# The opening of a two-layer attention and feed-forward kernel, rearranged around the first value projections

## The diff under test

- The first context (c0) and the V weights (V0) are loaded and split in four feature chunks each, every chunk with a semaphore of its own, and TensorE makes the four V projections of the first context chunk by chunk into banks 4 to 7.
- The constant rows of `k_stack` and `q_stack` are written by GpSimd; before, DMAs spread them from a small tile.
- K and Q projections have three staging buffers in place of two.
- The memory of the network weights (`w12`) serves as two more slots for early loads (the third context and the Q weights).
- The low parts of the second and third contexts are made by VectorE; before, GpSimd made them. The K weights are split whole; before, their first 128 columns came first.
- The list of steps has a new order.

```diff
-    const load.c0 load.K0 load.x0 ctx.0 w.K0first w.K0 s.norm0.0 s.norm0.1 s.norm0.2 load.c1 load.Q0 n.norm0.0
-    s.norm0.3 load.c2 n.norm0.1 load.V0 n.norm0.2 ctx.1 n.norm0.3 K.0.0.0 K.0.1.0 X.0.0 X.0.1 X.0.2 X.0.3 load.a0
-    w.Q0 K.0.0.1 ctx.2 Q.0.0 load.a1 Q.0.1 K.0.0.2 M.0.0.0.0 abs.0 M.0.0.0.1 K.0.1.2 M.0.0.1.0 w.V0 M.0.1.0.1
...
+    const opening ctx.1 V.0.0.0 load.c1 load.K0 w.K0 load.x0 V.0.1.0 load.c2 s.norm0.0 V.0.2.0 n.norm0.0 load.a0
+    V.0.3.0 V.0.2.1 load.Q0 s.norm0.1 s.norm0.2 s.norm0.3 V.0.1.1 n.norm0.1 K.0.0.0 n.norm0.2 ctx.2 n.norm0.3
+    V.0.0.1 K.0.0.1 X.0.0 load.a1 w.Q0 V.0.3.1 K.0.1.0 abs.0 load.a3 X.0.1 K.0.2.1 X.0.2 X.0.3 K.0.0.2 Q.0.0
+    abs.1 K.0.1.2 Q.0.1 M.0.0.0.1 load.a2 M.0.0.1.0 M.0.0.3.0 K.0.2.2 load.a5 M.0.0.1.1 bias.0 M.0.0.3.1 K.0.1.1
...
 def pair_bank(st):
-    return 4 + PAIR.index(st) % 2
+    n = PAIR.index(st)
+    return 4 + (n if n < SC else n % 2)
...
-    slot_of = {"c0": "r0", "K0": "r1", "c1": "p0", "Q0": "p1", "c2": "r0", "V0": "r1"}
+    slot_of = {"c0": "r0", "V0": "r1", "c1": "p0", "K0": "p1", "c2": "m0", "Q0": "m1"}
...
+                if st[0] == "opening":
+                    for k in range(KC):
+                        sp.dma_start(chunked(slot("c0"))[:, k, :], source("c0")[:, k, :]).then_inc(c0_landed[k], 16)
+                        sp.dma_start(chunked(slot("V0"))[:, k, :], source("V0")[:, k, :]).then_inc(v0_landed[k], 16)
...
-                        for row in (97, 98):
-                            sp.dma_start(k_stack[row:row + 1, :, :].rearrange("o h (c t) -> o (h c) t", t=P),
-                                         row_const[:, 1:2, :].to_broadcast([1, H * NC * SC, P])).then_inc(rows_landed, 16)
...
+            def opening():
+                ws = W_SLOT["V0"]
+                for k in range(KC):
+                    after(pe, c0lo_made, k)
+                    after(pe, v0lo_made, k)
+                    for s in range(SC):
+                        dst, keys = bank[pair_bank(("V", 0, s, 0))], slice(P * s, P * s + P)
+                        nc.tensor.matmul(dst, ctx_hi[:, k, keys], w_hi[:, ws, k, :], start=(k == 0), stop=False)
+                        nc.tensor.matmul(dst, ctx_hi[:, k, keys], w_lo[:, ws, k, :], start=False, stop=False)
+                        mm = nc.tensor.matmul(dst, ctx_lo[:, k, keys], w_hi[:, ws, k, :], start=False, stop=(k == KC - 1))
+                        if k == KC - 1:
+                            mm.then_inc(pair_done.sem, 1)
...
-                pe.wait_ge(stack_landed[j % 2], 48 * (j // 2 + 1))
+                pe.wait_ge(stack_landed[j % STAGES], 48 * (j // STAGES + 1))
...
+                nc.gpsimd.memset(k_stack[96:99, :, :].bitcast(F32), MS_PAIR).then_inc(rows_made, 1)
+                nc.gpsimd.memset(q_stack[96:97, 0:H // 2, :].bitcast(F32), 0.0).then_inc(rows_made, 1)
...
-                elif st[0] == "ctx" and st[1] > 0:
-
-                    c = st[1]
-                    span = slice(S * c, S * c + S)
-                    after(pool, ctx_made, 0)
-                    after(pool, ctxhi_made, c)
-                    nc.gpsimd.tensor_tensor(ctx_lo[:, :, span], chunked(slot(f"c{c}")), ctx_hi[:, :, span], ALU.subtract)\
-                        .then_inc(ctx_made.sem, 1)
```

More of the change, by code:

```diff
@@ L15 @@
+import struct
 from contextlib import ExitStack
@@ L61 @@
 ROWS = ROWS_MAX + 2
+STAGES = 3
+MS_PAIR = struct.unpack("<f", struct.pack("<ee", -MS, -MS))[0]
+MASKED_PAIR = struct.unpack("<f", struct.pack("<ee", MASKED, MASKED))[0]
 class Count:
@@ L87 @@
 LAYER0_MAXIMA = """
-    const load.c0 load.K0 load.x0 ctx.0 w.K0first w.K0 s.norm0.0 s.norm0.1 s.norm0.2 load.c1 load.Q0 n.norm0.0
-    s.norm0.3 load.c2 n.norm0.1 load.V0 n.norm0.2 ctx.1 n.norm0.3 K.0.0.0 K.0.1.0 X.0.0 X.0.1 X.0.2 X.0.3 load.a0
-    w.Q0 K.0.0.1 ctx.2 Q.0.0 load.a1 Q.0.1 K.0.0.2 M.0.0.0.0 abs.0 M.0.0.0.1 K.0.1.2 M.0.0.1.0 w.V0 M.0.1.0.1
-    K.0.2.0 K.0.3.0 M.0.0.2.1 M.0.0.3.0 M.0.1.2.0 load.a3 K.0.1.1 M.0.0.1.1 Q.0.2 load.a2 M.0.0.2.0 M.0.0.3.1
-    rows.0.0 M.0.1.3.1 K.0.2.2 M.0.1.0.0 abs.1 Q.0.3 M.0.1.1.1 bias.0 abs.2 K.0.2.1 load.a4 M.0.1.2.1 M.0.1.1.0
@@ new lines @@
+    V.0.0.1 K.0.0.1 X.0.0 load.a1 w.Q0 V.0.3.1 K.0.1.0 abs.0 load.a3 X.0.1 K.0.2.1 X.0.2 X.0.3 K.0.0.2 Q.0.0
+    abs.1 K.0.1.2 Q.0.1 M.0.0.0.1 load.a2 M.0.0.1.0 M.0.0.3.0 K.0.2.2 load.a5 M.0.0.1.1 bias.0 M.0.0.3.1 K.0.1.1
+    M.0.1.3.0 M.0.1.0.1 M.0.1.3.1 K.0.2.0 load.a4 M.0.0.2.0 abs.2 M.0.0.2.1 Q.0.2 abs.3 M.0.0.0.0 M.0.1.2.0
+    M.0.1.0.0 rows.0.0 Q.0.3 M.0.1.1.1 M.0.1.2.1 load.a7 K.0.3.0 abs.4 M.0.1.1.0 rows.0.1 M.0.2.0.1 M.0.2.3.0
+    M.0.2.1.1 K.0.3.2 M.0.2.0.0 M.0.2.2.1 abs.5 load.a6 M.0.2.3.1 K.0.3.1 M.0.2.2.0 M.0.3.0.0 M.0.2.1.0 abs.6
@@ L97 @@
+    V.0.0.2 M.0.3.3.1 load.O0 M.0.3.2.0 M.0.3.0.1 M.0.3.3.0 M.0.3.2.1 M.0.3.1.0 M.0.3.1.1 abs.7 V.0.2.2 load.t0
 """
 LAYER0_ATTENTION = """
[L100 to L103, removed]
@@ L104 @@
-    W.0.3.3
+    S.0.0.0 load.x1 means w.O0 V.0.1.2 load.t1 tern.0 load.t2 V.0.3.2 rows.0.2 S.0.0.1 load.t3 W.0.0.0 maskrow
+    S.0.0.2 tern.1 load.t4 rows.0.3 W.0.0.1 S.0.0.3 W.0.0.2 S.0.1.0 tern.2 W.0.0.3 S.0.1.1 load.t5 W.0.1.0
+    S.0.1.2 W.0.1.1 tern.3 load.t6 S.0.1.3 load.t7 load.K1 W.0.1.2 S.0.2.0 tern.4 W.0.1.3 S.0.2.1 W.0.2.0 late.0
+    S.0.2.2 W.0.2.1 S.0.2.3 load.V1 W.0.2.2 tern.5 S.0.3.0 W.0.2.3 S.0.3.1 tern.6 W.0.3.0 S.0.3.2 W.0.3.1 S.0.3.3
+    W.0.3.2 tern.7 W.0.3.3
 """
 LAYER0_NET = """
-    O.0.0 late.0 w.K1 O.0.2 O.0.1 s.norm2.0 O.0.3 s.norm2.1 n.norm2.0 K.1.0.0 C.0.0 load.V1 n.norm2.1 s.norm2.2
@@ L109 @@
[L109 to L112, removed]
+    O.0.0 O.0.1 w.K1 s.norm2.0 O.0.2 O.0.3 mask s.norm2.1 n.norm2.0 K.1.0.1 n.norm2.1 C.0.0 K.1.2.1 s.norm2.2
@@ L113 @@
+    C.0.1 s.norm2.3 K.1.2.2 R.0.0 n.norm2.2 K.1.1.1 R.0.1 U.0.0 C.0.2 n.norm2.3 K.1.0.0 R.0.2 U.0.1 A.0.0 K.1.0.2
+    load.Q1 Z.0.0 C.0.3 A.0.1 K.1.1.0 U.0.2 b2 R.0.3 K.1.1.2 Z.0.1 G.0.0 U.0.3 A.0.2 s.norm1.0 Z.0.2 G.0.1 A.0.3
+    w.V1 Z.0.3 load.O1 n.norm1.0 s.norm1.1 K.1.3.1 K.1.3.0 G.0.2 s.norm1.2 n.norm1.1 G.0.3 s.norm1.3 n.norm1.2
+    w.Q1 n.norm1.3 K.1.2.0 K.1.3.2
 """
 LAYER1_MAXIMA = """
-    X.1.0 X.1.1 X.1.2 X.1.3 w.O1 V.1.1.0 Q.1.0 Q.1.3 V.1.0.0 M.1.0.0.0 M.1.0.2.0 M.1.0.0.1 Q.1.1 M.1.0.1.1
@@ L117 @@
[L117 to L120, removed]
+    X.1.0 X.1.1 X.1.2 bias.1 X.1.3 w.O1 V.1.1.0 Q.1.0 Q.1.1 Q.1.3 M.1.0.3.0 M.1.0.2.0 M.1.0.1.0 V.1.0.0 M.1.0.0.0
@@ L121 @@
+    M.1.0.2.1 M.1.0.1.1 Q.1.2 M.1.0.3.1 M.1.1.0.1 V.1.2.0 late.1 M.1.1.3.0 M.1.0.0.1 load.g0 M.1.1.3.1 rows.1.0
+    V.1.1.2 M.1.1.2.0 M.1.2.1.1 M.1.2.0.0 V.1.1.1 M.1.1.1.0 M.1.2.3.1 M.1.2.1.0 load.u0 V.1.0.2 M.1.1.0.0
+    M.1.1.1.1 M.1.1.2.1 rows.1.1 load.d0 V.1.3.0 M.1.2.2.1 M.1.3.2.0 M.1.2.0.1 V.1.0.1 M.1.2.3.0 M.1.3.2.1
+    M.1.2.2.0 V.1.3.1 M.1.3.3.1 M.1.3.1.0 rows.1.2 M.1.3.0.0 V.1.2.2 M.1.3.1.1 M.1.3.3.0 M.1.3.0.1 load.u1
+    V.1.2.1
 """
 LAYER1_ATTENTION = """
-    S.1.0.0 load.d0 V.1.2.1 S.1.0.1 W.1.0.0 rows.1.2 S.1.0.2 W.1.0.1 load.g1 S.1.0.3 W.1.0.2 S.1.1.0 W.1.0.3
@@ L125 @@
-    S.1.1.1 split.u0 load.u1 W.1.1.0 S.1.1.2 W.1.1.1 S.1.1.3 W.1.1.2 split.g0 rows.1.3 S.1.2.0 load.u2 W.1.1.3
-    S.1.2.1 W.1.2.0 S.1.2.2 W.1.2.1 S.1.2.3 W.1.2.2 split.u1 S.1.3.0 W.1.2.3 S.1.3.1 load.g2 split.g1 W.1.3.0
-    S.1.3.2 W.1.3.1 S.1.3.3 W.1.3.2 W.1.3.3
+    S.1.0.0 load.g1 V.1.3.2 S.1.0.1 split.g0 W.1.0.0 S.1.0.2 W.1.0.1 S.1.0.3 W.1.0.2 rows.1.3 split.u0 S.1.1.0
+    W.1.0.3 S.1.1.1 W.1.1.0 S.1.1.2 W.1.1.1 S.1.1.3 W.1.1.2 S.1.2.0 W.1.1.3 S.1.2.1 W.1.2.0 S.1.2.2 W.1.2.1
+    S.1.2.3 split.u1 W.1.2.2 S.1.3.0 W.1.2.3 S.1.3.1 split.g1 W.1.3.0 S.1.3.2 W.1.3.1 S.1.3.3 W.1.3.2 W.1.3.3
@@ L128 @@
 """
 EXPERTS = """
-    O.1.0 s.normE.0 n.normE.0 O.1.1 O.1.3 O.1.2 experts
+    O.1.0 s.normE.0 O.1.1 n.normE.0 load.g2 O.1.2 load.u2 O.1.3 experts
 """
@@ L150 @@
 SCORES = [st for st in STEPS if st[0] == "S"]
-LOADS = [st[1] for st in STEPS if st[0] == "load" and st[1][0] != "x"]
+LOADS = ["c0", "V0"] + [st[1] for st in STEPS if st[0] == "load" and st[1][0] != "x"]
 EXPERT_LOADS = [f"{k}{e}" for e in range(E) for k in "gud"]
@@ L165 @@
 TR = [name for name in RING if name[0] in "RG"]
-def weight_columns(name):
-    return {"K0first": slice(0, P), "K0": slice(P, D)}.get(name, slice(0, D))
 def ring_bank(name):
     return RING_BANKS[RING.index(name) % len(RING_BANKS)]
+OPENING = [("V", 0, s, 0) for s in range(SC)]
 def pair_bank(st):
-    return 4 + PAIR.index(st) % 2
+    n = PAIR.index(st)
+    return 4 + (n if n < SC else n % 2)
 def pv_banks(g):
@@ L200, in program @@
     xT = sb("xT", [P, 2, KC, T], F16)
-    stage = sb("stage", [P, 2, 2, S], F16)
+    stage = sb("stage", [P, STAGES, 2, S], F16)
     o_sb, sum_sb = sb("o_sb", [P, T], F32), sb("sum_sb", [P, T], F32)
@@ L207, in program @@
     ident_bf = sb("ident_bf", [P, P], BF16)
-    row_const = sb("row_const", [1, 3, P], F16)
     mask_u8, mask_row = sb("mask_u8", [1, NC * S], U8), sb("mask_row", [1, NC * S], F16)
@@ L259, in program @@
     raw_slots |= {f"d{n}": k_flat[:, 2 * GU + (n - 1) * DW:2 * GU + n * DW].bitcast(F32) for n in (1, 2)}
```

(118 more changed lines are left out.)

14 lines of the change are left out of this document (removed).

## The program it belongs to

```python
x = x + L0_xattn(layernorm(x), ctx, ctx, ...)          # 16 heads of 32, D = 512
x = x + L0_ffn(layernorm(x), ...)                      # ternary weights, 8-bit activations, F = 2048
x = x + L1_xattn(layernorm(x), ctx, ctx, mask, ...)
x = x + L1_ffn(layernorm(x), ...)                      # 8 experts, two per row
# attention:
Q = (x_q @ W_Q + b_Q); K = (x_k @ W_K + b_K); V = (x_v @ W_V + b_V)
attn = softmax(Q @ K^T / sqrt(dk)); out = (attn @ V) @ W_O + b_O
```

## Baseline

| what | value |
|---|---|
| median of three runs, slowest core | 467.47 us |
| profiled execution: span of its slowest core (core 2; the cores span 455.2 to 474.0 us) | 474.0 us |
| TensorE busy | 424.5 us (90%) |
| VectorE busy | 335.3 us (71%) |
| ScalarE busy | 217.0 us (46%) |
| GpSimd busy | 47.1 us (10%) |
| chain that ended last: TensorE, VectorE, DMA | 53%, 21%, 11% of the span |

### One profiled run, no edit

One profiled execution on the slowest core, in us unless ns is written; L12 is line 12 of the kernel. 1 busy time (PEld: TensorE's weight loads), 2 busy tenths in 40 slices (PEclk: granted clock), 3 DMA queues, 4 the chain that ended last, 5 costly groups with the idle time before them and its releaser, 6 DMA issues.

```text
span 474.0 us, 8233 instructions; the slowest of 8 cores (455.2 to 474.0 us)
## 1 busy us (share of the span) xinstructions
PE 424.5 (90%) x3385; PEld 226.4 (48%) x3385; DVE 335.3 (71%) x453; ACT 217.0 (46%) x220; POOL 47.1 (10%) x82
## 2 busy tenths in 40 slices
PE   0767798989998997898998989999999989999997
PEld 0322343334554552344444434345555467777772
DVE  1832775886368768999997749992476778788733
ACT  3514316226879782156572621116789145244200
POOL 1513000020000000335131400000000000000000
PEclk9987899989999898999999999999999998888887
DMA  8998489994253535143248422332151699899400
GB/s 222 244 236 242 101 211 212 259 281 174 76 177 117 177 99 196 38 119 82 52 124 180 81 68 67 90 89 54 39 149 33 165 307 293 231 301 295 134 34 22
DMA packets 45495, 71.94 MB, mean 152 GB/s; under 512 B 4985, under 2 KB 17274, under 8 KB 45330
## 3 DMA queue, kind: packets, MB, share of 16 engines
q1 hardware_dynamic: 45458, 71.42, 54.8%
HBM read 57.48 MB, written 1.05 MB: 123 GB/s over the span
## 4 chain that ended last, share of the span: by engine, by line
PE 53%; DVE 21%; DMA 11%; issue 6%; ACT 5%; SPq 2%; POOL 2%; POOLq 0%; DVEq 0%; ACTq 0%
PE banks L525 9%; PE banks L527 9%; PE banks L526 9%; PE banks L765 7%; PE banks L616 5%; PE banks L643 5%; DMA k_stack<-stage 5%; PE banks L647 4%; DVE maxima L995 4%; PE banks L598 4%; DMA probs<-in_ctxT 3%; DVE probs L1085 2%; DMA raw<-in_w 2%; ACT probs L875 2%; DVE sum_sb L1030 2%
## 5 line engine op out<-in xcount | busy, mean ns | idle before, releaser
L995 DVE TENSOR_REDUCE maxima<-banks 128x2 f32<-128x1024 f32 x64 | 74.7, 1216 | 10.8 <-PE banks L598 10.8
L875 ACT ACTIVATE probs<-banks 128x1024 f32<-128x1024 f32 x64 | 61.9, 1024 | 10.5 <-PE banks L616 10.1
L841 ACT ACTIVATE stage<-banks,qkv_bias 128x512 f16<-128x512 f32 x32 | 21.8, 684 | 77.3 <-PE banks L527 42.8
L525 PE MATMUL banks<-ctx_hl,w_hi 128*128 128x512 f16 x96 | 38.4, 400 | 16.8 <-DVE w_lo L1197 12.5
L1213 DVE SCALAR_TENSOR_TENSOR stage<-banks,qkv_bias,stage 128x512 f16<-128x512 f32 x32 | 23.8, 747 | 30.2 <-ACT stage L841 30.2
L598 PE MATMUL banks<-k_stack,q_stack 97*128 97x512 f16 x128 | 33.4, 378 | 7.9 <-DVE maxima L995 4.2
L1030 DVE RECIPROCAL sum_sb<-banks 128x128 f32<-128x128 f32 (+1 forms) x14 | 27.7, 1981 | 17.4 <-PE banks L647 17.2
L616 PEld LDWEIGHTS banks<-q_stack,k_stack 99*128 99x128 f16 x384 | 25.7, 98 | 29.2 <-ACT probs L875 20.5
L849 ACT ACTIVATE v<-banks 128x512 f32<-128x512 f32 x24 | 14.3, 596 | 54.4 <-PE banks L527 54.2
L526 PE MATMUL banks<-ctx_hl,w_hi 128*128 128x512 f16 x96 | 38.4, 400 | 0.0
L527 PE MATMUL banks<-ctx_hl,w_lo 128*128 128x512 f16 x96 | 38.1, 397 | 0.0
(11 more groups left out here) (173 smaller groups left out, 843.0 us busy)
## 6 DMA issues: line engine op xcount, KB each, us to landing
raw<-in_gu SPq DMA_DIRECT2D x10, 1024.0 KB, 7.4
k_stack<-stage SPq DMA_DIRECT2D x72, 128.0 KB, 3.5
raw<-in_w SPq DMA_DIRECT2D x7, 1024.0 KB, 9.1
raw<-in_w1T SPq DMA_DIRECT2D x6, 1024.0 KB, 5.2
raw<-in_w2T SPq DMA_DIRECT2D x6, 1024.0 KB, 7.0
v<-in_gu SPq DMA_DIRECT2D x6, 1024.0 KB, 14.7
k_stack<-in_dw SPq DMA_DIRECT2D x5, 1024.0 KB, 8.4
q_stack<-stage SPq DMA_DIRECT2D x24, 128.0 KB, 3.3
```

The source lines that it names most:

```text
L525: nc.tensor.matmul(dst, lhs_hi(c), rhs_hi(c), start=(c == 0), stop=False)
L875: nc.scalar.activation(probs[:, i_st % 2, 2 * j:2 * j + 2, :], pairs[j][:, :, :], ACT.Exp, scale=float(DK) ** -0.5 / WS ** 2).then_inc(exp ...
L995: nc.vector.tensor_reduce(maxima[:, g % 2, 2 * j:2 * j + 2, t:t + 1].rearrange("p h o -> p (h o)"), pairs[MAX_PAIR[st]][:, :, :], AX, ALU. ...
```

## Expected

Load waits, then the load queue, then TensorE with VectorE were taken to bind the first 118.3 us. 7 us gained up to first scores plus 3 in attention: 467.5 - 10 = 457.5, rounded to 458 us, range 449 to 467 us.

## Timing with the edit

The kernel now needs 3.5% less time.

| | before | after |
|---|---|---|
| slowest core, median of four runs | 465.67 us | 449.1 us (448.8 to 449.62) |
| ratio to before, 95% interval | | 0.965 (0.9605 to 0.9694) |
| mean span of the eight cores | 460.0 us (29 executions, 457.8 to 461.7) | 441.3 us (4 executions, 440.7 to 441.8) |

The kernel became faster by 3.5%, 16.6 us. The last row of figures, the mean over the eight cores of one execution, scatters less than the slowest core, so the experiments are compared by it. Executions in which a die ran at a lower clock are left out of every figure, and so the kernels with the parts only and with the constant rows only rest on one execution each and the held opening on two; the undisturbed dies of their other executions have mean spans of 452.1 to 453.5 us, 454.9 to 455.9 us, and 450.0 and 451.5 us.

What follows compares the result with a forecast made beforehand.

Steps and rivals of the forecast that it cites:

- Start of the opening: At the kernel's start, TensorE begins the four value projections near 7 us and ends them near 16 us.
- First reduction at 48 to 50 us: At the end of the loading stretch, the first maximum was expected at 48 to 50 us, against 46.
- The price: In the early loads, 8 MB instead of 5 MB are issued up to the Q weights, 13 us at 227 GB/s.
- The maxima stage at about 62 us: Before the first scores, VectorE's 52.4 us sets the length, about 62 us with gaps; first scores near 111 us, 7 gained.
- The constant rows: In the early loads, the wait of the row constants, 15.8 us to land, goes; no separate gain was given.
- Attention 3 us shorter: The attention stage loses two value projections (5.2 us), but ScalarE holds 50.7 of its 61.7 us, so 3 us gained.
- The later stages taken as unchanged: Behind the attention stage, no change in time was claimed.
- The way to the other side: Late Q weights slip the first maximum to about 60 us; VectorE-bound, kernel ends at 470 us; slower by over 1% 0.09.

Runs made afterwards that it cites:

- the parts only: Kernel before with three staging buffers, constant rows by GpSimd, second and third contexts' low parts on VectorE, two early load slots; no opening or new order: 459.0 us.

## Review

### Why the prediction had the direction and missed the size

The forecast was 458 us, 9.5 us less than 467.47 us. Measured were 449.1 us against 465.67 us in the same comparison, 16.6 us less. The lower edge of the range, 449 us, just held the time, but the gain was nearly twice the forecast one. The sum that failed had 7 us up to the first exponentials, 3 us in the attention stage and nothing behind it; measured were 13.9, 1.5 and 5.0 us (means of the eight cores, one execution each, good to 2 or 3 us).

**The main cause of the gain is that TensorE gets work while the loads still come in.** The kernel before left it idle until 14.1 us on core 0 and busy 26.6 us up to 49.7 us. After, it starts at 6.5 us on the first chunk of the first context and of the V weights, and is busy 40.6 us up to 48 us. A kernel with everything of the change but this opening (the four value projections made chunk by chunk) and the order of the first two stages has a mean span of its eight cores of 451.5 us, against 441.3 us with them and 460.0 us before: 10.2 of the 18.7 us. TensorE's busy time is the same with and without them (407.4 and 406.4 us, mean of six cores), its idle time 34.6 against 43.4 us. Holding the opening until all its chunks were split moved the first product from 6.5 to 12.9 us and the mean span up by 7.4 us (5.5 and 9.3 us in two executions), so all or nearly all of the early start reaches the end. What the opening is worth without its order was not tried.

- **Start of the opening: right; its end 2 us late.** TensorE was expected near 7 us and through near 16 us; on core 0 it started at 6.5 us and issued the last product of the opening at 18.3 us.
- **First reduction at 48 to 50 us: wrong, in time and in reason.** It came at 56.1 us. The price was sought in the later Q weights; but they had landed by 32.9 us on core 0, and TensorE was busy 40.6 of the 41.5 us from 6.5 to 48 us, with value and K projections that otherwise fall behind the first reduction. It waited 2.8 us between there and its first score product. The stage behind it became 16.2 us shorter on core 0, more than the delay.
- **The maxima stage at about 62 us: wrong by its size.** It measured 53.9 us on core 0 against 70.1 before. The forecast took five value projections out of it and left VectorE's 52.4 us, read on core 2, as they were. But six value and two K projections left the stage: TensorE had 193 products in it in place of 284, and VectorE 43.3 us of work in place of 47.6 on core 0, as the low parts of the V weights (2.3 us) and of three projections (2.2 us) went as well. The stage is also 10.6 us longer than VectorE's work in it, so VectorE didn't set its length alone. Up to the first exponentials the mean core gained 13.9 us, not 7.
- **The constant rows: named, and priced at nothing. Wrong.** Their small copies kept the load queue full at 108 GB/s for 7 us (22 to 29 us of core 0), where 275 GB/s flow without them. With the rows written by GpSimd and nothing else the mean span was 455.7 us, 4.3 us less than before. The Trainium skill, "DMA: Bandwidth & Descriptors", Specifications, wants transfers of 512 B or more for the line rate; the trace fits that, as 472 of 788 packets in that window lay below, but no run shows that the packet size was the cause. The rates were in the trace of before.
- **The third staging buffer: not in the sum at all.** Alone in the old kernel it brings 1.2 us in the mean span and a ratio of 0.9999 (0.9962 to 1.0035); taken out of the new kernel it costs 6.2 us. In the new order ScalarE waits for a buffer to be copied out 18.7 us with two buffers and 7.1 us with three, on core 0 up to 120 us.
- **Attention 3 us shorter: oversized, as far as one execution tells.** From the first exponentials to the network the mean core gained 1.5 us (86.6 to 85.1), which is within the scatter; why it isn't more was not tried.
- **The later stages taken as unchanged: wrong.** Their new order alone, in the old kernel, gave 455.9 us of mean span, 4.1 us less, with the stretch from the network to the last reduction of layer 1 at 109.5 us in place of 114.3 on core 0.
- **The way to the other side**, Q weights so late that the first maximum slips to 60 us and a stage bound by VectorE from there: the slip half happened (56.1 us), but not by the Q weights, and the stage behind it was 16.2 us shorter on core 0.

The shares, by mean span: opening and its order 10.2 us, all parts together in the old order 5.9 (the constant rows alone 4.3), later order 4.1; that is 20.2 us against 18.7 measured for all. In the old order the third buffer brought 1.2 us, so most of its 6.2 us in the new one lies within the opening's share. The two load slots were never tried alone. Two terms rest on one execution each (constant rows and all parts), with the figures of before scattering from 457.8 to 461.7 us, so they are good to about 2 us. Which step of the later order saves what stays open.

### What to carry to other kernels

Look first at what the busiest engine does while the first loads arrive: with chunked loads a projection that needs only two operands can start it after a quarter of them, and where the engine has no gap behind it, as here, nearly all of the earlier start is kept. Where a queue is full but moves less than half of what it moved before (108 GB/s here against 297 in the 10 us ahead of it), look at the packets in it, and try to make constants on an idle engine instead. A buffer that is worth nothing in one order can be worth 6 us in the next, so try such parts again after the order has changed.

### What the runs showed that was not expected

In the profiled execution of before, cores 2 and 3 had a granted clock of 0.81 from about 390 us on while cores 0 and 1 of the same die kept 1.00, with TensorE busy all the time on each. Windows of core 3, then core 0:

```profile
420.00:430.00 10.00, 10.00 (x105) 7.77 (x104) 7.98 (x12) 3.82 (x3) 0.00 (x0) 0.81 0.99 276
```

```profile
420.00:430.00 10.00, 10.00 (x129) 8.00 (x126) 6.93 (x12) 3.78 (x3) 0.00 (x0) 1.00 1.01 322
```

The f32 products of the experts took 698 ns there (median) and 592 ns on core 0, and the two cores ended 13 us after it. The Trainium skill, "TensorE: Matmul & The Clock Gate", Part 1, Seeing it yourself, tells of a current limit that takes a whole die to 13/16 of the clock. The value agrees with 0.81, but here it held for two cores of the die and not for the other two, so the measurement decides.

The copies of the constant rows go from on-chip memory to on-chip memory. The Trainium skill, "DMA: Bandwidth & Descriptors", Why small descriptors are slow, exempts such transfers from the price of small packets; in this trace the queue moved 108 GB/s while they were in it. Each of these copies also writes a single partition, and no run tells that apart from the packet size, so whether the packets are the reason stays open.

Moving the low parts of two contexts from GpSimd (4.1 and 4.3 us) to VectorE made the old kernel 2.1 us slower in mean span, although the subtraction is shorter there (2.3 us). VectorE was busy only 15.8 of the 35.6 us of that stretch before, so its load as a whole isn't the reason; which wait grew was not found.
